# Convolution and weight packing ahead of a quantised FFN: down weights' maxima an iteration earlier, masked rows stored with the time blocks innermost

### What is the reference?

```python
# K: one filter of length L per channel, from log_dt, C, log_A_real, A_imag
y = irfft(rfft(u, n=2*L) * rfft(K, n=2*L)[None])[..., :L] + u * D[:, None]
y = y * (arange(L)[None, :] < length[:, None])[:, None, :]

def fake_quant(t, axis):
    s = maximum(max(abs(t), axis, keepdims=True) / 127, 1e-8)
    return clip(round(t / s), -128, 127) * s

def qlinear(x, w):                      # w: (out, in)
    return einsum('bsh,oh->bso', fake_quant(x, -1), fake_quant(w, 1))

h = silu(qlinear(y, w_gate)) * qlinear(y, w_up)     # 1024 -> 2752
out = x + qlinear(h, w_down)                        # 2752 -> 1024
```

### What does the change do?

- The masked rows `y` are laid out with the eight time blocks (c) innermost, not outermost: the mask's product writes with a stride, the maximum over c reads contiguously, and the rounding to `xq` reads with a stride.
- The inverse scales are spread by one TensorE transpose of a column that is broadcast along its free axis, in place of an identity scaled by VectorE (`diag`) and a matmul with ones.
- For the down weights, VectorE's `scale_w` of block i + 2 stands at the end of iteration i; before, that of block i + 1 stood in the middle of iteration i.
- SyncE issues the load of the down weights ahead of the wait for the first convolution and the filter load behind it; the wait for the stored gate and up scales moves from right behind their stores to the place where they are loaded back.

```diff
-    y = tail[:, 0:2 * L].rearrange("p (k c h b) -> p k c h b", k=2, c=NC, h=2)
+    y = tail[:, 0:2 * L].rearrange("p (k h b c) -> p k h b c", k=2, c=NC, h=2)
...
                 load_x(i + 2, par)
-
-                sp.wait_ge(conv_done, 2 * i + 1)
-                load_t(i + 2, par, 0)
             if down_stage(i) and has(i, WEIGHT_ITERS - 2):
                 sp.wait_ge(w_int_ready, pieces(i, BATCHES))
                 load_down(i + 2, par)
+            if has(i, TILES - 2):
+
+                sp.wait_ge(conv_done, 2 * i + 1)
+                load_t(i + 2, par, 0)
...
                 sp.wait_ge(w_int_ready, pieces(WEIGHT_ITERS - 1, BATCHES - 1) + 1)
+                sp.wait_ge(s_stored, 64)
...
-                sp.wait_ge(s_stored, 64)
...
-            dve.tensor_tensor(y[:, par, :, hh, :], ps_y[hh][:], mask[:], ALU.mult).then_inc(y_masked, 1)
+            dve.tensor_tensor(y[:, par, hh].rearrange("p b c -> p c b"), ps_y[hh][:], mask[:], ALU.mult).then_inc(y_masked, 1)
...
             dve.wait_ge(scale_step, 4 * i + 4)
-            dve.tensor_scalar(diag[:], ident[:], t_inv[:], None, ALU.mult).then_inc(diag_ready, 1)
...
-            dve.tensor_reduce(y_max[:], y[:, par].rearrange("p c h b -> p (h b) c"), X, ALU.max,
+            dve.tensor_reduce(y_max[:], y[:, par].rearrange("p h b c -> p (h b) c"), X, ALU.max,
                               apply_absolute_value=True).then_inc(y_max_done, 1)
...
-            v = y[:, par].rearrange("p c h b -> p c (h b)")
-            dve.tensor_tensor(v, v, ps_i[:].unsqueeze(1).to_broadcast([P, NC, P]), ALU.mult).then_inc(y_scaled, 1)
+            v = y[:, par].rearrange("p h b c -> p (h b) c")
+            dve.tensor_tensor(v, v, ps_i[:].unsqueeze(2).to_broadcast([P, P, NC]), ALU.mult).then_inc(y_scaled, 1)
...
-            dve.tensor_scalar(xq[:], v, ROUND, ROUND, ALU.add, ALU.subtract).then_inc(xq_ready, 1)
+            dve.tensor_scalar(xq[:], v.rearrange("p t c -> p c t"), ROUND, ROUND, ALU.add, ALU.subtract).then_inc(xq_ready, 1)
...
             if gate_stage(i) and has(i, GU_ITERS - 1):
-                scale_w(i + 1, 1 - par)
-            elif not gate_stage(i) and has(i, WEIGHT_ITERS - 1):
                 scale_w(i + 1, 1 - par)
...
             if gate_stage(i) and has(i, GU_ITERS - 2):
                 first_max(i + 2, par)
+            elif not isinstance(i, int) or DOWN_FIRST - 2 <= i < WEIGHT_ITERS - 2:
+                scale_w(i + 2, par)
...
-            pe.wait_ge(diag_ready, i + 1)
-            pe.matmul(ps_i[:], ones[:], diag[:], start=True, stop=True).then_inc(inv_spread, 1)
+            pe.wait_ge(scale_step, 4 * i + 3)
+            pe.transpose(ps_i[:], t_inv[:].to_broadcast([P, P]), ident[:]).then_inc(inv_spread, 1)
...
-            pe.wait_ge(diag_ready, at)
+            pe.wait_ge(scale_step, 4 * at)
```

More of the change, by code:

```diff
@@ L428, in convolve_and_pack @@
     s_rows = sb("s_rows", [GU_UNITS + DOWN_TILES, P])
-    y = tail[:, 0:2 * L].rearrange("p (k c h b) -> p k c h b", k=2, c=NC, h=2)
+    y = tail[:, 0:2 * L].rearrange("p (k h b c) -> p k h b c", k=2, c=NC, h=2)
     xq = tail[:, 2 * L:2 * L + L // 2].bitcast(BF16).rearrange("p (c t) -> p c t", c=NC)
-    y_max, diag = tail[:, 5 * L // 2:5 * L // 2 + P], tail[:, 5 * L // 2 + P:5 * L // 2 + 2 * P]
+    y_max = tail[:, 5 * L // 2:5 * L // 2 + P]
     t_max = sb("t_max", [P, 1])
@@ L449, in convolve_and_pack @@
     scale_step = sem("scale_step")
-    diag_ready = sem("diag_ready")
     inv_spread = sem("inv_spread")
```

### Where does the old version spend its time?

One profiled execution on the slowest core, in us unless ns is written; L12 is line 12 of the kernel. 1 busy time (PEld: TensorE's weight loads), 2 busy tenths in 40 slices (PEclk: granted clock), 3 DMA queues, 4 the chain that ended last, 5 costly groups with the idle time before them and its releaser, 6 DMA issues.

```text
span 1292.2 us, 19618 instructions
## 1 busy us (share of the span) xinstructions
PE 1236.7 (96%) x6559; PEld 671.3 (52%) x6654; DVE 921.0 (71%) x1543; ACT 406.2 (31%) x588; POOL 331.7 (26%) x318
## 2 busy tenths in 40 slices
PE   2899999999899999999999999999999999999998
PEld 0676777766664444444444444444444444444443
DVE  7799998978768665566666566667656667655666
ACT  3344544445542222232222222222222222222321
POOL 1233434323431112122111222211222211121220
PEclk9999999999999999999999999999999999999999
DMA  3599999988863232323332233233222333323224
GB/s 103 177 271 269 284 274 287 286 266 279 284 211 80 52 84 63 71 67 73 79 80 70 63 71 71 69 79 87 63 67 67 75 72 84 76 63 71 68 65 104
DMA packets 141001, 162.26 MB, mean 126 GB/s; under 512 B 104796, under 2 KB 105006, under 8 KB 139694
## 3 DMA queue, kind: packets, MB, share of 16 engines
q1 hardware_dynamic: 140974, 161.92, 46.3%
HBM read 113.31 MB, written 25.49 MB: 107 GB/s over the span
## 4 chain that ended last, share of the span: by engine, by line
PE 80%; DVE 8%; issue 5%; DMA 4%; ACT 1%; SPq 1%; POOL 1%; DVEq 0%; ACTq 0%; POOLq 0%
PE bank L1069 45%; PE bank L1083 21%; PE bank L850 10%; DMA chunk<-in_x 2%; PE bank L867 1%; PE bank L836 1%; DVE tail L796 1%; DVE tail L774 1%; PE bank L1086 1%; DMA rows<-in_x 1%; DVE w_max L741 1%; POOL w_int L634 0%; ACT wd L687 0%; DVE w_max L746 0%; PE bank L1096 0%
## 5 line engine op out<-in xcount | busy, mean ns | idle before, releaser
L1069 PE MATMUL bank<-wgu,rows 128*128 128x512 bf16 (+1 forms) x3009 | 596.9, 356 | 3.3
L1069 PEld LDWEIGHTS bank<-wgu,rows 128*128 128x128 bf16 x3072 | 291.2, 98 | 308.5 <-issue 6.8
L1126 DVE SCALAR_TENSOR_TENSOR chunk<-bank,sx_all,wide 128x512 f32<-128x512 f32 (+1 forms) x288 | 198.5, 708 | 251.1 <-PE bank L1069 251.1
L1230 POOL TENSOR_TENSOR w_int<-chunk,rounder 128x512 bf16<-128x512 f32 x186 | 174.4, 952 | 688.7 <-ACT chunk L1206 686.0
L1200 ACT ACTIVATE chunk<-chunk 128x512 f32<-128x512 f32 x192 | 112.4, 585 | 589.6 <-DVE chunk L1126 589.6
L1083 PE MATMUL bank<-wd,tail 128*128 128x512 bf16 x1271 | 284.3, 379 | 1.6
L850 PE MATMUL bank<-chunk 128*128 128x512 f32 (+7 forms) x1024 | 263.1, 410 | 0.1
L850 PEld LDWEIGHTS bank<-chunk 128*128 128x128 f32 x1024 | 176.2, 191 | 85.0 <-issue 54.4
L1083 PEld LDWEIGHTS bank<-wd,tail 128*128 128x128 bf16 x1302 | 127.0, 98 | 146.3
L634 POOL TENSOR_TENSOR w_int<-wide,rounder 128x1024 bf16<-128x1024 f32 (+1 forms) x68 | 130.0, 1921 | 230.3 <-ACT wide L666 158.2
L1206 ACT ACTIVATE chunk<-chunk,h_inv 128x512 f32<-128x512 f32 x192 | 118.5, 665 | 80.5 <-DVE h_inv L1147 80.5
(11 more groups left out here) (137 smaller groups left out, 598.8 us busy)
## 6 DMA issues: line engine op xcount, KB each, us to landing
chunk<-k_rev SPq DMA_DIRECT2D x64, 512.0 KB, 6.2
tail<-in_x SPq DMA_DIRECT2D x62, 256.0 KB, 3.9
out_x<-tail SPq DMA_DIRECT2D x62, 256.0 KB, 3.2
wide<-in_L_ffn_w_gate SPq DMA_DIRECT2D x22, 512.0 KB, 6.7
wide<-in_L_ffn_w_up SPq DMA_DIRECT2D x22, 512.0 KB, 8.9
wide<-in_L_ffn_w_down SPq DMA_DIRECT2D x8, 1376.0 KB, 7.4
chunk<-in_x SPq DMA_DIRECT2D x34, 256.0 KB, 6.6
rows<-in_x SPq DMA_DIRECT2D x32, 256.0 KB, 6.2
```

The source lines that it names most:

```text
L1069: last = pe.matmul(bank[:, 0:n], xq[:, par, c, :], wgu[:, NC - 1 - c, first + cols.start:first + cols.stop], start=(c == 0), stop=(c == NC ...
L1126: dve.scalar_tensor_tensor(out=buf[j % 2][:, 0:n], in0=bank[:, 0:n], scalar=sx, in1=s[:, cols], op0=ALU.mult, op1=ALU.mult).then_inc(gu_sc ...
L1230: pool.tensor_tensor(h_int[:, piece(j)], h[:, par, piece(j)], rounder[:].to_broadcast([P, n]), ALU.subtract).then_inc(h_int_ready, 1)
```

### What were the times without the change?

| | |
|---|---|
| time, median of 3 runs | 1289.55 us (1288.41 to 1290.99) |
| profiled execution: its time, its span | 1293.98 us, 1292.2 us |
| granted TensorE clock, mean | 0.999 |
| busy: TensorE, VectorE, ScalarE, GpSimd | 1236.7 (96%), 921.0 (71%), 406.2 (31%), 331.7 (26%) us |
| 90 to 240 us, each 50 us: TensorE busy | 48.74, 49.00, 49.06 us |
| the same: VectorE busy | 46.26, 46.36, 45.12 us |
| the same: DMA busy share | 0.96, 0.96, 0.97 |
| 290 to 340 and 340 to 390 us: TensorE busy | 44.91, 46.40 us |
| the same: VectorE busy; DMA busy share | 38.94, 36.67 us; 0.85, 0.70 |

### What happened to the run time?

About level: a run takes 0.29% less time than it did.

| | before | after |
|---|---|---|
| median of the runs timed together (11 each) | 1290.1 us | 1286.62 us (1283.32 to 1290.43) |
| ratio, 95% interval | | 0.9971, 0.9958 to 0.9984 |
| profiled execution: its time, its span | 1293.98, 1292.2 us | 1286.62, 1284.8 us |
| busy: TensorE, VectorE, GpSimd | 1236.7, 921.0, 331.7 us | 1233.3, 926.0, 342.1 us |
| 21 gate and up iterations, 8 down iterations | 217.0, 94.9 us | 218.9, 86.1 us |

The kernel became 3.5 us faster, 0.3%; 9 us had been forecast. The last row is read from the starts of TensorE's transposes of the row maxima: from the first to the 22nd, and from there to the 30th (before: 61.5, 278.5, 373.4 us; after: 61.2, 280.1, 366.2 us). The profiled execution of before was itself 3.9 us slower than its median.

What follows compares the result with a forecast made beforehand. The prediction took TensorE to bound the packing stage. It summed 1289.55 - 7 (idle before the down weights' transposes) - 1.5 (removed TensorE passes) to about 1281 us, with the layout at nothing; range 1276.5 to 1288 us.

Steps and rivals of the forecast that it cites:

- The failed step: VectorE, packing: maximum falls from 1939 to 1212 ns, masked stores (686 ns, two per iteration) and rounding lengthen; these about cancel.
- The order: Down weights, 300 to 390 us: maxima an iteration earlier, load issued sooner; 7 of 8.6 us of TensorE idle go.
- The spread: TensorE, packing: one of two 301 ns passes goes from each of 32 iterations, counted as 1.5 us.
- The discount for DMA close behind: TensorE, packing: the removed 301 ns passes are overlapped and DMA is close behind, so only 1.5 us is counted.
- The rival that ends slower: Packing: stores double to 1.37 us, rounding outweighs maximum; VectorE paces 31 iterations, 0.4 us each: about 1295 us; slower 0.11.

### Why was the prediction wrong?

It forecast 1281 us, 8.5 us under the 1289.55 us then known; measured were 1286.62 us, 3.5 us under the kernel before.

- **What happened, outright.** Two parts gained 14.7 us and one part lost 10.8. The down weights' order alone brought the kernel before from 1290.5 to 1279.3 us (-11.3); the spread of the inverse scales by one transpose on top of it brought 1275.9 us (-3.4); the layout with the time blocks innermost brought 1286.6 us (+10.8). Alone on the kernel before, the layout cost 10.7 us as well.
- **The failed step: the layout was counted as neutral.** The prediction set the faster maximum (1939 to 1208 ns) against the longer masked stores and rounding and said that these about cancel. They do not, in busy time or in device time. Per iteration the maximum saves 0.73 us; the two stores (687 to 1089 ns each) add 0.80 us, and the rounding (1124 to 1771 ns in the mean, with its waiting for GpSimd) adds 0.65, so that VectorE was busy 926.0 us with the layout and 907.6 without it. And the two sides are not worth the same. With the rounding reading contiguously the changed kernel took 1281.1 us, with the stores contiguous 1281.5, with both 1276.4 (kernels that leave out the reordering, run for their time alone): the rounding's stride costs 5.5 us, the stores' 5.1. With both contiguous and the maximum still fast, the kernel was no faster than with the old layout (1276.4 against 1275.9): the faster maximum brought nothing.
- **Why they don't cancel.** Stores, scaling and rounding follow one another from the end of a convolution to SyncE's store of the rounded rows, behind which later loads stand in program order. From the start of that masked store to that store it took 2.85 us in one iteration with the old layout and 3.98 us with the new one. The maximum stands behind the rounding in VectorE's list; in the kernel with both strides taken out, what it saves became idle time of VectorE (35.9 against 30.3 us ahead of the masked stores, 7.5 against 1.6 ahead of reading the turned maxima) and longer waiting of the rounding for GpSimd (43.8 against 36.0 us of rounding). The runs show what each stride costs. By which wait it reaches TensorE is only in part shown: in the gate and up part TensorE's listed waits, for x and for the row maxima, fell from 7.5 to 0.6 us without the layout, while that part became 10.3 us shorter; with the rounding contiguous it still waited 5.6 us for x, and yet the kernel was 5.5 us faster.
- **The order: the mechanism was right, the size too small.** TensorE's wait ahead of the weight transposes was to go, and it went. 7 of 8.6 us of idle were counted; the order alone gave 11.3 us, 10.6 of them in the eight down iterations (94.9 to 84.3 us). The count began at 300 us, and the down iterations begin at 278.5: over all of them the profile before shows 9.9 us of that idle time, nearly the whole gain. Where the rest came from was not isolated.
- **The spread: right, too small.** 1.5 us were counted, 3.4 measured. The discount for DMA close behind was wrong: at a DMA busy share of 0.99 to 1.01 with and without the transpose, the usual iteration still fell from 10.1 to 9.9 us with it.
- **Luck.** Measured against the forecast, the order and the spread gave 6.2 us more and the layout took 10.8 us that were put at nothing. These errors offset each other in part, and only so did the time come within 6 us of the forecast and inside its range of 1276.5 to 1288 us.
- **The rival that ends slower** had the right suspect, strided stores and rounding, but wanted stores of 1.37 us; at 1.09 us they already cost 5 us. The stores lengthened by 0.40 us each, so this case needed no doubling to matter, and it deserved a term of the sum and not only a tail.
- **A page that bears on it.** The Trainium skill, page "SBUF — State Buffer", section "Door 1: The DMA port swizzle", states that consecutive accesses within one 16-byte line of SBUF run at full bandwidth and that each access to a new line pays. The trace agrees in direction: with neighbours 32 bytes apart the stores took 1089 ns against 686, and the fastest rounding 1083 ns against 693.

### What carries over to other kernels?

Work moved from one operation to another on the same engine need not cancel, even where the busy times do; ask of each whether it stands on the path from one engine's result to the next transfer. A layout that makes one reader contiguous makes its writer and other readers strided: put the stride into the step that nobody waits for. When a change has three parts, price them one by one; the best kernel here was the change without its layout (1275.9 us).

### What had not been expected

Stride has different prices in different operations of VectorE: a maximum over 1024 fp32 values 512 bytes apart took 1939 ns (1208 when contiguous), a rounding of 1024 values read 32 bytes apart 1083 ns at the fastest (693), and a masked store of 512 values written 32 bytes apart 1089 ns (686).

The rounding also varies, from 693 to 2430 ns in the kernel before and from 1083 to 2834 ns in the changed one, and the traces show why: it takes turns with GpSimd. In all eight traces a rounding with no GpSimd operation beside it took 693 to 695 ns when contiguous and 1083 to 1095 when strided. One that began while a GpSimd operation had 0.2 us or more to run ended 0.55 us (contiguous) or 0.94 to 0.97 us (strided) after the end of that operation. Pieces of 1024 columns that GpSimd began during a rounding ended 1.75 to 1.79 us after its end, where an undisturbed one takes 1.89 us. Here are a strided pair, from the changed kernel, and a contiguous pair, from the kernel with both strides taken out; each first line holds two pieces of GpSimd, the second of which ends at 101.20 and 101.78 us:

```profile
97.44 3.76 POOL L634 TENSOR_TENSOR w_int<-wide,rounder 128x1024 bf16<-128x1024 f32 x2 [5.98 <-ACT wide L666]
99.70 2.46 DVE L799 TENSOR_SCALAR tail<-tail 128x1024 bf16<-128x1024 f32 x1
```

```profile
98.02 3.76 POOL L634 TENSOR_TENSOR w_int<-wide,rounder 128x1024 bf16<-128x1024 f32 x2 [6.73 <-ACT wide L666]
99.94 2.40 DVE L799 TENSOR_SCALAR tail<-tail 128x1024 bf16<-128x1024 f32 x1
```

So a mean over all roundings mixes the price of the stride, about 0.39 us, with the chance of starting behind GpSimd, and whatever moves the rounding in time changes its length.

In the kernel with the layout alone, TensorE lost more than it idled. The first line below is a transpose block after a wait of 2.10 us, the second the convolution behind it, the third the next convolution:

```profile
317.74 0.62 PE L867 MATMUL bank<-identb,w_int 128*128 128x128 bf16 x8 [2.10 <-POOL w_int L634]
...
318.38 5.74 PE L850 MATMUL bank<-chunk 128*128 128x512 f32 x16
...
324.56 4.11 PE L850 MATMUL bank<-chunk 128*128 128x512 f32 x16
```

The table by stretch of the same kernel (TensorE busy, weight loads, VectorE, ScalarE, GpSimd, granted clock, DMA share, GB/s):

```profile
316.00:318.00 2.00, 0.26 (x5) 0.26 (x6) 1.97 (x2) 0.83 (x1) 2.00 (x3) 1.00 0.35 135
318.00:322.00 4.00, 4.00 (x14) 2.00 (x12) 3.28 (x6) 1.02 (x1) 1.18 (x1) 0.57 0.90 261
322.00:326.00 4.00, 4.00 (x24) 2.98 (x23) 2.92 (x6) 2.86 (x2) 0.11 (x1) 1.00 1.03 345
```

After 2 us in which TensorE was busy for only 0.26, the granted clock averaged 0.57 over the next 4 us, so most of that stretch ran at 1.2 and not 2.4 GHz, and the same 16 matmuls took 1.63 us longer. The same happened once more at 356 us (granted clock 0.66 from 355 to 360 us, 5.26 us for these matmuls). In the profiles of the other seven kernels the granted clock was 1.00 from 60 to 400 us. So part of the 10.7 us that the layout cost alone is time of the clock, which the changed kernel did not lose, and that the layout cost nearly the same in both is in part coincidence.
